# Expert tiles of a mixture-of-experts layer issued in groups of four instead of two

**Profiler page.** One profiled execution on the slowest core, in us unless ns is written; L12 is line 12 of the kernel. 1 busy time (PEld: TensorE's weight loads), 2 busy tenths in 40 slices (PEclk: granted clock), 3 DMA queues, 4 the chain that ended last, 5 costly groups with the idle time before them and its releaser, 6 DMA issues. The chain is left out here.

```text
span 4021.5 us, 66841 instructions
## 1 busy us (share of the span) xinstructions
PE 3390.8 (84%) x25360; PEld 2185.8 (54%) x25360; DVE 2651.4 (66%) x5570; ACT 2553.2 (63%) x4979; POOL 1587.7 (39%) x1940
## 2 busy tenths in 40 slices
PE   3888999989888889898998989999898888888855
PEld 2444555656555456565555656655565555555544
DVE  4667567676677776767677676667767777777410
ACT  1445666666667676666766666676666666766733
POOL 1102225253363634426253442425344453635253
PEclk8788999989889899999999999999999989998877
DMA  6000223222223232323332232323223232322344
GB/s 215 1 1 14 95 78 120 78 96 87 87 98 99 97 103 94 106 80 105 95 111 89 96 101 84 117 79 113 88 95 101 82 110 87 112 92 94 114 142 149
DMA packets 219044, 382.67 MB, mean 95 GB/s; under 512 B 23784, under 2 KB 170600, under 8 KB 218600
## 3 DMA queue, kind: packets, MB, share of 16 engines
q0 software_dynamic: 55040, 255.34, 18.8%
q1 hardware_dynamic: 163688, 123.05, 10.2%
HBM read 297.05 MB, written 83.90 MB: 95 GB/s over the span
## 5 line engine op out<-in xcount | busy, mean ns | idle before, releaser
L1170 DVE TENSOR_REDUCE neg_max<-two 128x2 fp32r<-128x1024 f32 x1024 | 1245.5, 1223 | 643.9 <-PE two L698 636.1
L876 ACT ACTIVATE probs<-bank 128x512 f32<-128x512 f32 x2048 | 1115.3, 599 | 469.7 <-PE bank L718 466.2
L718 PE MATMUL bank<-Qs,Km 32*128 32x512 f32 x2048 | 620.7, 518 | 29.0 <-ACT probs L876 20.7
L801 PE MATMUL bank<-w_rows,hid 128*128 128x128 f32 x3840 | 574.5, 297 | 52.1 <-ACT hid L904 36.3
L730 PE MATMUL bank<-probs,val 128*32 128x512 f32 x4096 | 597.8, 658 | 5.1 <-ACT head_out L881 1.7
L801 PEld LDWEIGHTS bank<-w_rows,hid 128*128 128x128 f32 x3840 | 508.8, 205 | 156.0 <-ACT hid L904 55.6
L698 PE MATMUL two<-Km,Qs 32*128 32x512 f32 x2048 | 532.3, 517 | 70.6 <-DVE neg_max L1170 63.6
L904 ACT ACTIVATE hid<-bank,w_rows 128x256 f32<-128x256 f32 x960 | 385.5, 480 | 83.7 <-PE bank L791 76.1
L1418 POOL TENSOR_TENSOR y_sb<-y_sb,w_rows 128x256 f32<-128x256 f32 x240 | 179.2, 747 | 611.2 <-ACT y_sb L913 610.2
L698 PEld LDWEIGHTS two<-Km,Qs 32*128 32x128 f32 x2048 | 197.0, 190 | 394.1 <-DVE neg_max L1170 191.8
L1394 POOL DMA_INDIRECT xs<-parts,row_of x256 | 256.5, 1002 | 195.8 <-DVE w_row_of L1273 131.1
(11 more groups left out here) (261 smaller groups left out, 5906.1 us busy)
## 6 DMA issues: line engine op xcount, KB each, us to landing
xg<-xs SPq DMA_DIRECT2D x240, 256.0 KB
ys<-y_sb SPq DMA_DIRECT2D x240, 128.0 KB, 1.8
xs<-x SPq DMA_DIRECT2D x12, 640.0 KB, 16.6
x<-in_x SPq DMA_DIRECT2D x16, 256.0 KB, 3.6
xs<-parts,row_of POOLq DMA_INDIRECT x256, 2.4
y_g<-ys,row_of POOLq DMA_INDIRECT x256
out<-x SPq DMA_DIRECT2D x16, 256.0 KB, 2.5
w_rows<-all_w,w_row_of POOLq DMA_INDIRECT x240, 5.5
```

Source lines behind the costliest of these rows:

```text
L718: pe.matmul(for_act("s", n, step, g)[:], Km[rows, t % 2, P * kt:P * (kt + 1)], Qs[rows, t % 2, :], start=True, stop=True).then_inc(act_fil ...
L801: last = pe.matmul(dst[:, 0:P], hid[:, tile % 2, c, P * h:P * (h + 1)], w2, start=(c == 0), stop=(c == HC - 1))
L876: act.activation(probs[:, step % 2, g, :], filled("s", n, step, g)[:], ACT.Exp, scale=SCALE).then_inc(act_freed, 1)
L1170: dve.tensor_reduce(neg_max[:, t % 2, qt, cols], filled("max", n, t, qt, half)[:].rearrange("p (g k) -> p g k", g=2), AX_X, ALU.max, negat ...
```

**Starting point.**

| quantity | before |
|---|---|
| time, median of 3 | 4039.7 us |
| the profiled execution: its time, its span | 4023.36 us, 4021.5 us |
| TensorE matmul busy (PE) | 3390.8 us, 84% |
| VectorE busy (DVE) | 2651.4 us, 66% |
| ScalarE busy (ACT) | 2553.2 us, 63% |
| GpSimd busy (POOL) | 1587.7 us, 39% |
| mean granted TensorE clock | 0.924 |

**Computes.**

```python
h = x + attention(layer_norm(x, ln1_w, ln1_b), w_qkv, b_qkv, w_o, b_o)   # 16 heads of 8
t = layer_norm(h, ln2_w, ln2_b)
tw, ti = top_k(softmax(t @ w_gate), 2);  tw = tw / sum(tw)                # 2 of 8 experts
for e in range(8):
    we = sum(where(ti == e, tw, 0.0))
    out = out + we * (gelu(t @ w1[e] + b1[e]) @ w2[e] + b2[e])            # 128 -> 512 -> 128
return h + out
```

**Modification.** The tiles of a pair of runs (all pairs but the last) stood two at a time at each of eight quarters. They now stand four at a time at every other quarter. Of such a group all four `hid` steps stand in the burst ahead of the quarter's scores; the `out` steps of the first two tiles stand there too, and those of the last two are spread over the quarter, as all four were before. The transposes of the last two tiles now stand inside the burst, and three of the four weight loads are issued earlier.

```diff
 def burst(m, i):
 
-    return 2 * m + 2.75 + i / 4
+    return 2 * m + 2.75 + i / 2
...
-        at, odd = burst(m, s // 2), s % 2
-        out.append((at - (0.1 if odd else 0.23), ("w_load", m, s)))
-        out.append((at - 0.14 + 0.01 * odd, ("x_load", m, s)))
-        out.append((at - 0.08 + 0.03 * odd, ("x_turn", m, s)))
+        at, i = burst(m, s // 4), s % 4
+        out.append((at - (0.4, 0.32, 0.24, 0.1)[i], ("w_load", m, s)))
+        out.append((at - 0.14 + 0.01 * i if i < 2 else at - 0.001 * (4 - i), ("x_load", m, s)))
+        out.append((at - 0.08 + 0.03 * i if i < 2 else at + BURST / 4 * (2 * i - 1.1) / 8, ("x_turn", m, s)))
         for h in range(2):
-            out.append((at + BURST * (2 * odd + h + 0.25) / 4 / 4, ("hid", m, s, h)))
-            last = at + (BURST + (1 - BURST) * (2 * odd + h + 0.35) / 4) / 4
+            out.append((at + BURST / 4 * (2 * i + h + 0.25) / 8, ("hid", m, s, h)))
+            last = (at + BURST / 4 * (2 * i + h + 2.8) / 8 if i < 2 else
+                    at + (BURST + (1 - BURST) * (2 * (i - 2) + h + 0.35) / 4) / 4)
             out.append((last, ("out", m, s, h)))
         out.append((last + 0.02, ("y_store", m, s)))
```

**Estimate beforehand.** It took TensorE and its hand-offs to ScalarE and VectorE as the bound. Saving 2.4 us per group gave 145 us over 60 groups; a third, about 50 us, was counted, giving 3990 us, range 3890 to 4110 us.

**Outcome.** The edit cost 10.2% of the run time.

The kernel after took 4437.8 us (median of 4) against 4035.9 us for the kernel before on the same chips: 1.1016 times as long, 95% interval 1.0989 to 1.1044. It is 402 us slower.

A forecast was written before the change was run, and what follows sets the result against it.

The forecast's parts named there:

- TensorE and its hand-offs bind the kernel; VectorE and ScalarE have room.: Where the change acts, TensorE is busy 87% and binds with its hand-offs to ScalarE and VectorE; VectorE 71%, ScalarE 69%.
- Halving the bursts saves 60 pairs of table loads, 154 us of ScalarE time.: In the first 15 pairs of runs, bursts fall from 120 to 60, removing 60 table-load pairs of 2.57 us each.
- One burst of four takes about 14 us.: On ScalarE, two table loads (2.57 us), sixteen gelus (6.4 us), casts and copies (some 3 us), plus waits on TensorE.
- Two bursts cost 16.4 us, so 2.4 us are saved for each group.: Each burst takes 8.2 us from gelu table load to first exponential; one of four replaces two, saving 145 us over 60 groups.
- A quarter without tiles shrinks by less than the work taken out, so a third of the gain is left.: In emptied quarters, removed matmuls had filled TensorE's waits and the clock is lower; about 50 us of gain remains.
- counter-case: Emptied quarters return only about 5 us each, filled ones grow by 6.5 us: 4130 us; slower by over 0.3%, chance 0.35.
- The clock.: In the stretch without tiles TensorE was still 82% busy, at a granted clock of 0.82 against 0.94.

**Why the prediction missed.**

A quarter is the attention of four heads of a run; a group's w1 matmuls and gelus form a burst ahead of a quarter's scores. Lengths are taken from the cast of one quarter's queries to that of the next; a filled stretch holds a burst of four tiles, an emptied one none. The main cause of the 402 us: a stretch that took four tiles instead of two grew by 6.8 us on average, and those that lost their tiles gave no time back. Over the 52 groups of runs 4 to 29 the filled stretches lost 353 us and the emptied ones another 39 us. That emptied quarters return next to nothing at these places was shown by taking most of the tile work of every second group out of the kernel before and giving it to nobody: 4011 us against 4031, about 0.3 us for each of 60 groups. There 2100 of 25360 matmuls fell away, and TensorE was busy as long as before (3376.9 against 3390.8 us), as its mean granted clock fell from 0.924 to 0.870.

- *TensorE and its hand-offs bind the kernel; VectorE and ScalarE have room.* True as an average over 1000 us (VectorE 71%), and misleading. At the end of a quarter the next scores wait for the last row maximum. In one traced case VectorE had no gap there, and the tiles' w1 matmuls had filled the time that TensorE waits anyway (0.41 us of wait left before, 1.92 us after); on average such a place gained about 0.9 us of wait.
- *Halving the bursts saves 60 pairs of table loads, 154 us of ScalarE time.* The loads fell by half, at 1.28 us each, and ScalarE's busy time by 116 us. Nothing of it was seen at the end.
- *One burst of four takes about 14 us.* Right: 14.3 us, in one traced burst and as the mean of 38.
- *Two bursts cost 16.4 us, so 2.4 us are saved for each group.* This is the step that failed, in two ways. The 8.2 us for one burst were read from one that was longer than most: the mean of 86 bursts of the kernel before is 6.8 us, so that two cost 13.6 us, and one burst of four saves nothing even by this measure. And the distance from the gelu table load to the next exponential is not what a quarter would lose with the burst gone: other steps of the list stand in it, some of its matmuls lie over waits for VectorE, and the clock falls when they go. Measured, a quarter grew by 6.8 us when its two tiles became four, and one that lost its tiles gave nothing.
- *A quarter without tiles shrinks by less than the work taken out, so a third of the gain is left.* The discount was far too small: it left a positive remainder where none was. The counter-case had the growth nearly right (6.5 us against 6.8, without a working, so in part by luck) but still let an emptied quarter return 5 us. The range ended at 4110 us, short of that counter-case's own 4130 us.
- *The clock.* It was named, as 0.82 in the stretch without tiles, and then not priced. The mean granted clock fell from 0.924 to 0.845, which is 767 us more at 1.2 GHz. TensorE was busy 255 us longer with the same 25360 matmuls, and idle 168 us longer. Filler matmuls in the emptied quarters lengthened the kernel before by 267 us but the kernel after by only 172 us, where they raised the clock to 0.89; if they cost the same in both but for the clock, the extra slow time costs about 200 us, an estimate. In a traced case the granted clock went from 1.00 to 0.50 within the third of three windows of 2 us in which TensorE was busy for 0.74, 1.00 and 1.31 us. The Trainium skill ("TensorE: Matmul & The Clock Gate", section "What's actually happening") has it that "the default state is throttled, and activity releases the throttle". This trace agrees. The Trainium skill (the same page, section "Terms") puts the penalty at the throttled time times the share of clock lost, which would make 384 us of 767, an estimate. The 255 us of added busy time are less than that, and the measurement decides.

How much is VectorE alone was measured too: with each row maximum over half of the keys the kernel after fell from 4438 to 4256 us, the kernel before from 4026 to 3934, so the distance shrank from 402 to 322 us. With the groups of four at the other two quarters the kernel took 4357 us: a better place returns 80 us, as one of the two emptied stretches of a run then gave back 3.0 us, while the filled ones grew by 6.7 and 7.6 us. The added waits and the lower clock overlap, and they were not separated further: whether the clock falls only because of VectorE's waits stays open.

**What to carry to other kernels.**

Price a piece of work by what its place returns without it, not by the stretch of time it occupies, and take that stretch from many places and not from one. Work of the bottleneck engine that lies over another engine's wait can be free where it is; gathered elsewhere it cost 6.8 us a group here, while the places it left kept their length at a lower matmul clock. To find this out, thin the work in place, add it nowhere, and look at time and clock together.

**What was unexpected of the hardware.**

Less matmul work made a stretch longer. With most of the tile work of every second group left out, one stretch that had lost three quarters of its w2 matmuls went from 26.1 us at a granted clock of 1.00 to 28.1 us at 0.82; averaged over runs 4 to 29 it went from 26.7 to 28.3 us.

Work put into idle time was hidden only in part. Zero-weight filler matmuls that kept TensorE busy for 372 us lengthened the kernel before by 267 us, although its TensorE was idle for 631 us; in the kernel after, idle for 799 us, 385 us of them cost 172 us.
